# Writing the empty rows of a sorted token array ahead of time, and splitting the first requests of the experts' stage

### What is the reference?

```python
h = layernorm(x) * (1 + ca) + sa
x = x + ga * attention(h, W_qkv, W_o)      # 16 heads of 16, causal, ALiBi
h = layernorm(x) * (1 + cb) + sb
e = argmax(h @ Wg + bg)                    # one of 8 experts for each token
y = gelu(h @ W1[e] + b1[e]) @ W2[e] + b2[e]
return x + gb * y
```

### Which lines change?

All 34,816 rows of the eight regions are written as empty rows during rounds 1 to 7 of attention, in 34 requests of 1024 rows, one or two after the maxima of each chunk; the tails and their wait are gone. The loads for round 1, and those for the mix stage, move from the start of attention to behind the maxima of its second and third chunk. Slot 0's rows are requested by SyncE and its bias by ScalarE; slot 1's requests move into the experts' stage.

```diff
 # attention, SyncE
-                load_round(sp, g, 1, 1)
-                (loads of wo, wg, bg; 256 empty rows at FILL)
+                def load_for_mix(): (loads of wo, wg, bg)
+                def fill(first, rows):
+                    sp.dma_start(g.sorted_h[first:first + rows, :].rearrange("(n p) d -> p n d", p=P),
+                                 g.filler[:].unsqueeze(1).to_broadcast([P, rows // P, ROW])).then_inc(filler_out, 16)
...
                         if (r, a) == (0, 0):
                             load_part(0)
                             load_part(1)
+                        elif (r, a) == (0, 1):
+                            load_round(sp, g, 1, 1)
+                        elif (r, a) == (0, 2):
+                            load_for_mix()
+                            sp.wait_ge(filler_set, 2)
+                            fill(FILL, TS)
+                        elif r:
+                            for n in range(FILLS * (q - CPB) // (NIT * CPB - CPB), FILLS * (q - CPB + 1) // (NIT * CPB - CPB)):
+                                fill(n * FROWS, FROWS)
...
-                sp.wait_ge(filler_out, 16)
+                sp.wait_ge(filler_out, 16 * (FILLS + 1))
 # mix, SyncE
-                sp.wait_ge(tails_set, 1)
-                for e in range(E // 2):
-                    fill_tail(sp, e)
...
                 sp.wait_ge(tables_set, 2)
-                sp.wait_ge(tails_out, 16 * E)
                 sp.wait_ge(scattered, 16 * NT)
-                for i in range(2):
-                    load_slot(sp, g, i)
+                load_rows(sp, g, 0)
 # mix, ScalarE
-                act.wait_ge(tails_set, 1)
-                for e in range(E // 2, E):
-                    fill_tail(act, e)
+                act.wait_ge(tables_set, 2)
+                load_bias(act, g, 0)
 # experts, SyncE
+                load_rows(sp, g, 1)
+                load_bias(sp, g, 1)
                 sp.wait_ge(zeroed, 1)
...
-                    load_slot(sp, g, i)
+                    load_rows(sp, g, i)
+                    load_bias(sp, g, i)
 # load_slot cut in two
+def load_rows(queue, g, i):
+    r = queue.value_load(g.start[i:i + 1, 0:1], min_val=0, max_val=FILL)
+    queue.dma_start(g.ht[:, i % 2, 0:TILES[i], :],
+                    g.sorted_h[bass.ds(r, TILES[i] * P), :].rearrange("(n p) d -> p n d", p=P)
+                    ).then_inc(g.h_in[i % 2], 16)
+def load_bias(queue, g, i):
+    e = queue.value_load(g.expert[i:i + 1, 0:1], min_val=0, max_val=E - 1)
+    queue.dma_start(g.b1c[:, i % 2, :], g.b1_cols[bass.ds(e, 1)].rearrange("a p n -> p (a n)")).then_inc(g.h_in[i % 2], 16)
```

More of the change, by code:

```diff
@@ L930, in stage_attention @@
         MOPS = 3
+        FROWS = 8 * P
+        FILLS = FILL // FROWS
+        assert FILLS * FROWS == FILL
         wst = g.mod[:].rearrange("p b i d -> p (b i d)").rearrange("p (u n) -> p u n", u=2)
@@ L952, in _, with load_for_mix @@
             def _(sp):
-                load_round(sp, g, 1, 1)
[L954 to L959, removed]
+                def load_for_mix():
+                    sp.dma_start(g.wo_in[:], g.woT.rearrange("(k p) n -> p k n", p=P)).then_inc(g.mix_in, 16)
+                    sp.dma_start(g.wg_s[:], g.wg.rearrange("(k p) e -> p k e", p=P)).then_inc(g.mix_in, 16)
+                    sp.dma_start(g.bg_s[:], g.bg.unsqueeze(0).to_broadcast([P, E])).then_inc(g.mix_in, 16)
+                def fill(first, rows):
+                    sp.dma_start(g.sorted_h[first:first + rows, :].rearrange("(n p) d -> p n d", p=P),
+                                 g.filler[:].unsqueeze(1).to_broadcast([P, rows // P, ROW])).then_inc(filler_out, 16)
                 def load_part(m):
@@ L985, in _ @@
                     if kind == "rows":
+                        q = r * CPB + a
                         sp.wait_ge(w_read, w_at["rows", r, a] + 1)
@@ L1332, in stage_mix @@
         begin, whose = sb("begin", [P, 1]), sb("whose", [P, 1])
-        tails = sb("tails", [P, E], i32)
         tables_set = sem("tables_set4")
-        dve, tails_set, tails_out = sem("dve4"), sem("tails_set"), sem("tails_out")
+        dve = sem("dve4")
         region = g.const[:, C_REGION:C_REGION + E]
@@ L1343, in at_tile @@
             return u // TPC, u % TPC
[L1345 to L1348, removed]
         with nc.Block() as block:
@@ L1505, in place_slots @@
                     link.n = 0
-                    nc.vector.tensor_copy(tails[:], g.ends[:]).then_inc(tails_set, 1)
                     link(nc.vector.tensor_tensor(amount[:], g.ends[:], region, ALU.subtract))
```

### What did one profiled run look like?

How to read it: one execution, slowest core, us unless ns; L and a number is a source line. 1 busy time by engine, 2 the same in 40 slices (tenths; PEclk the granted TensorE clock), 3 DMA queues, 4 the chain that set the end, 5 groups by cost and what they waited for, 6 DMA issues and landing times. The chain is left out here.

```text
span 1243.1 us, 26394 instructions
## 1 busy us (share of the span) xinstructions
PE 1120.9 (90%) x9355; PEld 554.0 (45%) x9355; DVE 943.1 (76%) x1572; ACT 873.6 (70%) x1774; POOL 524.9 (42%) x860
## 2 busy tenths in 40 slices
PE   7889678899999999999999999999898199999995
PEld 4545222332333333333333333322377189899874
DVE  5656698898898999999999999992288256666653
ACT  3675256687788888888888888888665066666663
POOL 3000134555556655746746631111158424444532
PEclk9999688899999999999999999999898589999998
DMA  9897601151132151241241130001167542222210
GB/s 305 274 360 160 114 1 35 36 104 52 53 69 71 36 120 36 70 70 52 69 88 36 52 54 2 2 2 52 51 228 246 139 146 71 67 72 76 62 38 6
DMA packets 74688, 111.17 MB, mean 89 GB/s; under 512 B 12789, under 2 KB 58233, under 8 KB 73342
## 3 DMA queue, kind: packets, MB, share of 16 engines
q1 hardware_dynamic: 68194, 95.82, 28.7%
q0 software_dynamic: 5280, 12.61, 3.2%
q10 hardware_dynamic: 1088, 1.05, 0.4%
HBM read 78.15 MB, written 32.88 MB: 89 GB/s over the span
## 5 line engine op out<-in xcount | busy, mean ns | idle before, releaser
L1168 DVE TENSOR_REDUCE part<-ps_s 128x2 f32<-128x1024 f32 (+2 forms) x576 | 636.6, 1158 | 59.1 <-PE ps_s L1033 39.3
L1130 ACT ACTIVATE pr<-ps_w 128x512 f32<-128x512 f32 (+2 forms) x1152 | 578.9, 578 | 132.0 <-PE ps_w L1058 125.1
L1058 PE MATMUL ps_w<-qh,kh 53*128 53x512 f16 (+3 forms) x1280 | 332.0, 355 | 19.3 <-DMA qh<-mrow 10.5
L1078 PE MATMUL ps_o<-pr,vall 128*32 128x512 f32 (+3 forms) x2560 | 303.3, 547 | 0.3
L1033 PE MATMUL ps_s<-kh,qh 51*128 51x512 f16 (+3 forms) x1280 | 267.1, 361 | 29.3 <-DVE part L1168 22.9
L1058 PEld LDWEIGHTS ps_w<-qh,kh 53*128 53x128 f16 x1280 | 96.7, 94 | 273.5 <-ACT pr L1130 221.8
L1212 POOL TENSOR_SCALAR_AFFINE_SELECT pr<-pr 128x512 f32<-128x512 f32 x128 | 80.0, 635 | 195.7 <-ACT pr L1130 194.8
L1250 POOL TENSOR_SCALAR mod<-mod,ffn 128x256 f32<-128x256 f32 x128 | 118.1, 922 | 99.6 <-ACT pr L1130 97.9
L1876 ACT ACTIVATE vall<-ps,b1c,ffn 128x256 f32<-128x256 f32 (+1 forms) x184 | 86.7, 520 | 78.0 <-PE ps L1821 78.0
L1901 DVE SCALAR_TENSOR_TENSOR early<-vall,ffn,early 128x512 f16<-128x512 f32 (+1 forms) x92 | 61.9, 673 | 89.1 <-ACT early L1879 89.0
L1033 PEld LDWEIGHTS ps_s<-kh,qh 51*128 51x128 f16 x1280 | 66.0, 94 | 129.8 <-DVE part L1168 95.6
(11 more groups left out here) (234 smaller groups left out, 1092.7 us busy)
## 6 DMA issues: line engine op xcount, KB each, us to landing
w1p<-in_w_dram SPq DMA_DIRECT2D x8, 1024.0 KB, 9.3
w1p<-in_w SPq DMA_DIRECT2D x8, 1024.0 KB, 9.0
qk_rows<-parts SPq DMA_DIRECT2D x64, 128.0 KB, 5.0
mod<-in_w_dram SPq DMA_DIRECT2D x16, 512.0 KB, 4.6
mod<-in_w SPq DMA_DIRECT2D x16, 512.0 KB, 3.4
w_rows<-parts SPq DMA_DIRECT2D x16, 512.0 KB, 3.3
w2p<-w_rows SPq DMA_DIRECT2D x8, 1024.0 KB
qh<-qk_rows SPq DMA_DIRECT2D x48, 128.0 KB
```

The source lines that it names most:

```text
L1058: mm = nc.tensor.matmul(ps_w[:, bank, n * w:(n + 1) * w], kh[r % 2][row:row + R_ALL, j % 2, kb * P:(kb + 1) * P], qh[r % 2][row:row + R_AL ...
L1078: mm = nc.tensor.matmul(ps_o[HW * j:HW * (j + 1), col:CH], vall[b][:, kb, at:at + HW], pr[:, (r * NS + s) % NPR, j, col:CH], start=(kb == ...
L1130: nc.scalar.activation(pr[:, gs % NPR, j:j + h, col:CH], ps_w[:, n % NW, 0:h * w].rearrange("p (h q) -> p h q", h=h), ACT.Exp, scale=exp_s ...
L1168: nc.vector.tensor_reduce(into, ps_s[:, at % 2, :, 0:h * n].rearrange("p b (h k) -> p b h k", h=h), AX.X, ALU.max).then_inc(s_read, 1)
```

### How fast was the old version?

| | us |
|---|---|
| Median of three runs (lowest, highest) | 1246.2 (1240.88, 1246.89) |
| The profiled execution: time, span | 1245.14, 1243.1 |
| Busy: TensorE / VectorE / ScalarE / GpSimd | 1120.9 / 943.1 / 873.6 / 524.9 |
| First reduction of attention | 125.93 |
| Last scatter of tokens issued | 977.1 |
| First and last request of a tail | 971.9, 977.1 |
| First transposition of the experts' stage | 991.92 |

### What was expected?

Two transfer waits hold every engine where the change acts; elsewhere VectorE's reductions set attention and TensorE the experts' stage. 1246.2 - 3.8 (start of attention) - 7.4 (mix to experts) = 1235.0 us, added writes hidden; range 1229 to 1241.5.

### Faster or slower?

New time over old: 0.989, so faster.

The kernel with the change takes 1229.01 us (median of 8 runs, 1226.51 to 1236.58) against 1245.66 us (8 runs, 1240.88 to 1247.97): ratio 0.989, interval 0.986 to 0.992. On another chip it was 1228.49 us against 1247.49 us, ratio 0.985, interval 0.983 to 0.988. It is faster, by 16.7 us on the first chip and 19.0 on the second, where 11.2 were predicted. The runs of each kernel lie in two groups with different mean granted clock of TensorE, before 1238.5 to 1243.1 (9 of 30 runs) and 1245.1 to 1249.5 (21), after 1226.5 to 1229.6 (10 of 13) and 1235.6 to 1236.6 (3), so that the medians differ by more than the middles of like groups: 12.1 us for the shorter runs (1240.9 and 1228.8), 11.6 for the longer (1247.5 and 1235.9).

A forecast was written before the change was run, and what follows sets the result against it.

The forecast's parts named there:

- the sum: Whole kernel: 1246.2 - 3.8 - 7.4 = 1235.0 us, range 1229 to 1241.5; faster by over 0.5% given 0.84.
- Start of attention: TensorE's score product, with the row maxima ahead of fourteen requests, starts near 139.5 us instead of 143.36: 3.8 us less.
- VectorE sets attention's pace elsewhere: Attention away from the two waits: set by VectorE's reductions, which the change does not touch; no size given.
- The wait for the tails: Between mix and experts: without tails, slot 0's rows requested at 981.5 us instead of 987.66; part of the 7.4 us.
- The split of the first requests: Experts' opening: TensorE needs only the landing, 2.7 + 0.3 us behind the request, starting at 984.5; part of the 7.4.
- The writes: Attention: 34 writes of 1 MB ask for 34 x 4.8 = 164 us of some 800, expected hidden behind the maxima.
- the danger named for them: Seven round boundaries: a write ahead of the next chunk's maxima costs 34 us, about 1269 us; slower given 0.04.

### Why the direction was right and the medians moved further than the sum

The main cause is two waits on transfers that stood in front of everything else. One is at the start of attention, where the row maxima queued behind large loads. The other is between the mix and the experts' stage, where the first rows could be requested only when the tails (the empty rows behind each expert's tokens) had landed. With the early loads alone put back ahead of the first row maxima the kernel took 1240.14 us, with the tails alone put back (and no early writes) 1234.94, against 1229.01 with the whole change and 1245.66 without it.

**Start of attention: right in mechanism, 3.8 us predicted, 4.9 to 5.3 measured in the traces.** The prediction was that the four requests for the row maxima would no longer queue behind fourteen others and the loads for later stages, and that the gain would carry to the end. TensorE's product started at 138.29 us instead of 143.36, and with the loads put back it stood 6.03 us again. The term was too small because a request of 257 KB, 2.7 us to landing, was taken as the price; TensorE went on 1.1 us after the last of the small ones was issued (137.20 to 138.29). The Trainium skill, "DMA: Bandwidth & Descriptors", section "Queues, rings and completion order", says that on each DMA engine descriptors are consumed in the order of the ring. The trace agrees: with the loads ahead the DMA share was 1.04 from 130 to 140 us and the maxima waited; without them it was 0.18. In the first pair of traces the gain was 5.3 us at attention's first output and grew to 6.2 by its seventh, while one spell at 1.2 GHz between the first two outputs was shorter (158 to 168 us before, 155 to 162 after). That all of it carries to the end is not shown for every run: with the loads put back, the kernel's shorter runs (four of ten) were only 2.8 us longer than the shorter runs with the whole change, and its longer runs 4.9 longer than the longer ones. The premise that VectorE sets attention's pace elsewhere is not shown either: over 460 us in the middle it was busy 428 us, TensorE 445.

**The wait for the tails: right, 6.2 us predicted (request 4.4 us behind the last scatter), 6.2 to 6.9 measured.** The request came 3.7 and 3.9 us behind the scatter in the two traces with the change, 10.6 and 10.2 in the two without. With the tails alone put back it came 9.3 us behind it, and the kernel took 5.9 us more.

**The split of the first requests: 1.2 us predicted, 1.5 measured at the opening, nothing seen in the times.** From the request of the first rows to TensorE's start it took 2.78 us instead of 4.26, as four requests no longer go out one after another ahead of the opening. From that request to the end of the kernel every trace with the split takes 252.3 to 253.2 us and every one without it 254.8 to 255.4. The timed runs did not show it: with the four requests back on one queue the kernel took 1229.19 us. The Trainium skill, "DMA: Bandwidth & Descriptors", section "Issuing engines are not separate DMA queues", says that starting transfers from several engines saves only the time in which they are issued. The trace with one queue fits: the opening waited for the last issue, at 975.77 us, 3.5 us behind the first.

**The writes: hidden as predicted, but not for the size predicted, and the danger named for them was not the one that exists.** 164 us of DMA time in some 800 were expected to hide, with a wait in front of the maxima at round boundaries as the danger. Over 21 chunks in the middle of attention the kernels with no writes, with them and with twice as many take 460.2 us each, at a DMA share of 0.22, 0.41 and 0.63. The 24 writes issued in that stretch thus took 0.19 of its 460 us, about 3.6 us each where 4.8 were reckoned, so that all 34 took some 124 us by estimate; the seven rounds that hold them last 619 us. Twice as many cost 6.0 us all the same, in the trace mostly in one place: a request for expert weights went out at 330.92 us instead of 322.59, GpSimd waited 8.6 us for it, its mask came late and TensorE stood 3.8 us. The reserve is thus less than double, and it ended at GpSimd's input, not at the maxima.

**The sum: 11.2 us predicted; 16.7 and 19.0 between medians, 12.1 and 11.6 between like runs.** The runs of either kernel lie in two groups some 7 us apart, the shorter runs with the higher mean granted clock of TensorE. The shorter ones were 9 of 30 before and 10 of 13 after; they are 12.1 us apart, the longer ones 11.6, and the change of shares makes up the rest of the medians' difference. The prediction left this clock out. Whether the shorter waits made the shorter runs more frequent is open. That the median of 1229.01 us still lies in the predicted range of 1229 to 1241.5, at its very edge, is luck, and on the second chip 1228.49 lies just below it.

The traces cannot settle the parts to the last us, since both of the kernel before are of longer runs and both of the kernel after of shorter ones. The stretches of the start, the tails and the experts' stage give 6.2 + 6.9 + 3.1 = 16.2 us in the first pair and 5.0 + 6.2 + 2.5 = 13.7 in the second, where another 4.3 lie within attention, 4.0 of them in two places where the clock stood lower. Both sums are more than 12.1, and which part is smaller between like runs is not shown; the low cost of putting the loads back points at the start. Another 2.1 of the 18.3 us between the first two traces lie in the mix stage and belong to one execution, since a second trace of the kernel before has 85.9 us there and not 88.3.

### What carries over to other kernels?

A small transfer on which every engine waits belongs ahead of large ones in its queue, above all at the start of a stage where nothing is there to cover it. Work that has to land before a stage opens, but doesn't depend on what came just before, can go into a stage with idle DMA engines; what then has to be looked at is every other request in that queue, not only the most frequent one. For terms of 2 us in a kernel whose runs spread over 10, compare stretches of several traces, not medians, and look first at how the runs of each kernel are grouped.

### What had not been expected of the hardware

TensorE's granted clock fell to 1.2 GHz while it was busy: with the early loads put back it was busy 9.87 of 10 us up to 852 us and 3.37 of the next 4, and from 856 to 866 the clock was 0.53. In the kernel after, the same work ran at full clock, and the last two chunks took 56.7 us instead of 61.8. This is not the change's: of two traces of the kernel before, one has 56.7 us there and one, with a fall at the same place, 59.5. TensorE's longest wait just ahead of the fall, 0.53 us, stands in the kernel after too. What distinguishes these executions was not found.
